# Message and node-value chunks scattered to dst order as they are made, instead of stored in src order and gathered later

## The diff under test

The message stage and both expansions now scatter each 128 chunks from SBUF straight to their places in dst order, by two indirect DMAs of GpSimd for a group; in the message stage these stand in GpSimd's queue seven groups behind the gathers that feed it. The three sums stages load their chunks in order by one plain DMA of SyncE for a group. The lists of chunk numbers are made the other way round. `msg_rows` serves all three stages, is zeroed in full by 122 DMAs of ScalarE's queue ahead of the lists, and `val_rows` is gone. `msg_out` and `val_out` have four buffers instead of two. In the sums, VectorE reads the two addresses of `acc` after the first comparison instead of before it, and makes each addition after the next comparison.

```diff
-            def gather_rows(l, table, width):
...
-                    for h in range(2):
-                        gather(got[g % 4][:, h, 0:CH * width], table,
-                               dst_idx[:, 2 * g + h:2 * g + h + 1]).then_inc(got_rows[g % 4], 16)
+            LAG = 7
+            for g in range(G + LAG):
+                if g < G:
...
+                        gather(xs_buf[g % 4][:, h, :, :].rearrange("p t c -> p (t c)"), xd_rows,
+                               src_idx[:, 2 * g + h:2 * g + h + 1]).then_inc(xd_got[g % 4], 16)
+                if g >= LAG:
+                    j = g - LAG
+                    pool.wait_ge(msgs_ready, j + 1)
+                    pool.wait_ge(pieces_copied, j + 1)
+                    for h in range(2):
+                        scatter(dst_idx[:, 2 * j + h:2 * j + h + 1],
+                                msg_out[j % 4][:, 0, h * CH:(h + 1) * CH, :].rearrange("p t c -> p (t c)")).then_inc(msg_stored[j % 4], 16)
+            for l in range(2):
...
+                for g in range(G):
+                    for h in range(2):
+                        pool.wait_ge(val_copied[l], 2 * g + h + 1)
+                        scatter(dst_idx[:, 2 * g + h:2 * g + h + 1],
+                                val_out[g % 4][:, h, :, :].rearrange("p t c -> p (t c)")).then_inc(val_stored[l][g % 4], 16)
# SyncE: loads in place of stores
+            def load_rows(l, i, q, warm=True):
+                if warm:
+                    sp.wait_ge(pacc2_ready[l], i * 8 + (2 * q - 6))
+                sp.dma_start(got[q][:, :, :], msg_v[:, bass.ds(i * 8 + 2 * q, 2), :]).then_inc(got_rows[q], 16)
# ScalarE, expansion
-                            act.wait_ge(val_stored[l][q % 2], i * 32 + 16 * (q // 2))
-                        act.activation(val_out[q % 2][:, h, :, :], ps_val[q % 2 * 2 + h], ACT.Copy).then_inc(val_copied[l], 1)
+                            act.wait_ge(val_stored[l][q], i * 32)
+                        act.activation(val_out[q][:, h, :, 0:3 * D], ps_val[q % 2 * 2 + h], ACT.Copy).then_inc(val_copied[l], 1)
# VectorE, sums
-                    if warm > 0:
-                        at = [acc_at(i, q - 1, h, 2) for h in range(2)]
                     for k in range(3):
                         t = slice(cuts[k], cuts[k + 1])
                         last = lanes(lane_hot2[s][:, t, :], rel[:, t, :], t.stop - t.start)
-                        if k < 2 and warm > 0:
-                            dve.wait_ge(pacc2_ready[l], i * 8 + (2 * q + k - 1))
-                            add_at(i, q - 1, k, at[k], ps_sum[(q - 1) % 2 * 2 + k], acc2_added[l])
-                    last.then_inc(lhot2_ready[l], 1)
+                        if k == 2:
+                            last.then_inc(lhot2_ready[l], 1)
+                        if k == 0 and warm > 0:
+                            at = [acc_at(i, q - 1, h, 2) for h in range(2)]
+                        if k > 0 and warm > 0:
+                            h = k - 1
+                            dve.wait_ge(pacc2_ready[l], i * 8 + (2 * q + h - 1))
+                            add_at(i, q - 1, h, at[h], ps_sum[(q - 1) % 2 * 2 + h], acc2_added[l])
```

More of the change, by code:

```diff
@@ L93, in gnn_kernel @@
         src_byte = dram("src_byte", [LW, CH * P], U8)
-        msg_rows = dram("msg_rows", [ZERO + P, CH * RW], BF16)
-        val_rows = dram("val_rows", [ZERO + P, CH * 3 * D], BF16)
+        msg_rows = dram("msg_rows", [ZERO, CH * RW], BF16)
         ident = sb("ident", [P, P])
@@ L206, in gnn_kernel @@
         put_src = sb("put_src", [P, NW], I32, of=pb)
-        put_dst = sb("put_dst", [P, NW], I32, of=pb)
         val_src = sb("val_src", [P, NW], of=pb)
@@ L272, in gnn_kernel @@
         apart = sb("apart", [P, FAR_TILES, 2 * P], BF16, of=pe_)
-        msg_out = [sb(f"msg_out{k}", [P, 2, 2 * CH, RW], BF16, of=pe_) for k in range(2)]
+        msg_out = [sb(f"msg_out{k}", [P, 2, 2 * CH, RW], BF16, of=pe_) for k in range(4)]
         rel_st = [sb(f"rel_st{k}", [P, 2 * CH, 2], BF16, of=pe_) for k in range(2)]
@@ L286, in gnn_kernel @@
         wide_tab2 = [sb(f"wide_tabb{k}", [P, 2, 6 * D], BF16, of=pf) for k in range(2)]
-        val_out = [sb(f"val_out{k}", [P, 2, CH, 3 * D], BF16, of=pf) for k in range(2)]
+        val_out = [sb(f"val_out{k}", [P, 2, CH, RW], BF16, of=pf) for k in range(4)]
         node_h = sb("node_h", [P, NBP, D], of=pf)
@@ L370, in gnn_kernel @@
         pacc_ready, acc_added = sem("pacc_ready"), sem("acc_added")
-        msg_stored = [sem(f"msg_stored{k}") for k in range(2)]
+        msg_stored = [sem(f"msg_stored{k}") for k in range(4)]
         got_rows = [sem(f"got_rows{k}") for k in range(4)]
@@ L380, in gnn_kernel @@
         val_copied = [sem(f"val_copied{l}") for l in range(2)]
-        val_stored = [[sem(f"val_stored{l}_{k}") for k in range(2)] for l in range(2)]
+        val_stored = [[sem(f"val_stored{l}_{k}") for k in range(4)] for l in range(2)]
         parts_ready = [sem(f"parts_ready{l}") for l in range(3)]
@@ L408, in gnn_kernel @@
         xd_v = xd_rows.rearrange(flat).rearrange("(s e c) -> e s c", e=P, c=COLS * XW)
-        msg_v = msg_rows[0:ZERO, :].rearrange("(s p) c -> p s c", p=P)
-        val_v = val_rows[0:ZERO, :].rearrange("(s p) c -> p s c", p=P)
+        msg_v = msg_rows.rearrange("(s p) c -> p s c", p=P)
         turn_v = src_wide_v.rearrange("(t k p) -> k t p", k=P, p=P)
@@ L438, in _ @@
                 sp.dma_start(to.rearrange("(p c) o -> p (c o)", p=P), list_keep[:, 0, :]).then_inc(lists_cleared, 16)
-            zero_b = list_keep[:, :, :].rearrange("p l c -> p (l c)").bitcast(BF16)
-            sp.dma_start(msg_rows[ZERO:ZERO + P, :], zero_b[:, 0:CH * RW]).then_inc(none_cleared, 16)
-            sp.dma_start(val_rows[ZERO:ZERO + P, :], zero_b[:, 0:CH * 3 * D]).then_inc(none_cleared, 16)
             sp.wait_ge(sorted_ready, 1)
@@ L479, in load_src @@
                 sp.dma_start(to[:, :], of[bass.ds(g * (2 * CH * P), 2 * CH * P)].partition_broadcast(P)).then_inc(got_it, 16)
[L481 to L485, removed]
             for q in range(4):
@@ L491, in _ @@
                 load_src(sw_in[q], sw_got[q], q + 4)
-            store_msgs(0, 0)
             with sp.Fori(1, LAST) as i:
@@ L496, in _, with load_all @@
                     load_src(sw_in[q], sw_got[q], i * 4 + (q + 4))
-                    store_msgs(i, q - 3)
-            for q in range(-3, 4):
-                store_msgs(LAST, q)
-            for l in range(2):
[L502 to L508, removed]
+            def load_rows(l, i, q, warm=True):
+                if warm:
+                    sp.wait_ge(pacc2_ready[l], i * 8 + (2 * q - 6))
+                sp.dma_start(got[q][:, :, :], msg_v[:, bass.ds(i * 8 + 2 * q, 2), :]).then_inc(got_rows[q], 16)
+            def load_all(l):
+                for q in range(4):
+                    load_rows(l, 0, q, warm=False)
+                with sp.Fori(1, G // 4) as i:
+                    for q in range(4):
+                        load_rows(l, i, q)
+            sp.wait_ge(p3_done, 1)
+            for k in range(4):
+                sp.wait_ge(msg_stored[k], 32 * (G // 4))
+            load_all(0)
+            for l in range(2):
                 for q in range(4):
@@ L514, in _ @@
                         load_src(sw_in2[q], sw2_got[l][q], i * 4 + (q + 4), src_byte_v)
-                        store_vals(i, q)
-                for q in range(4):
-                    store_vals(LAST, q)
+                for k in range(4):
+                    sp.wait_ge(val_stored[l][k], 32 * (G // 4))
+                load_all(l + 1)
             sp.wait_ge(out_ready, 1)
@@ L581, in _ @@
                 mark(src_list, put_src[:, b:b + 1], val_src[:, b:b + 1])
-                mark(dst_list, put_dst[:, b:b + 1], val_dst[:, b:b + 1])
+                mark(dst_list, put_src[:, b:b + 1], val_dst[:, b:b + 1])
             mark(dst_list, put_pad[:, :], val_pad[:, :])
@@ L594, in _, with scatter @@
             pool.wait_ge(wide_stored, 32)
-            for g in range(G):
-                if g >= 4:
-                    pool.wait_ge(xs_used, g - 3)
-                for h in range(2):
-                    gather(xs_buf[g % 4][:, h, :, :].rearrange("p t c -> p (t c)"), xd_rows,
-                           src_idx[:, 2 * g + h:2 * g + h + 1]).then_inc(xd_got[g % 4], 16)
-            def gather_rows(l, table, width):
+            def scatter(index, rows):
+                return pool.indirect_dma_start(out=msg_rows, out_offset=bass.IndirectOffsetOnAxis(index, 0), in_=rows, in_offset=None,
+                                               bounds_check=ZERO - 1, oob_is_err=False)
@@ new lines, in _ @@
+            LAG = 7
+            pool.wait_ge(none_cleared, 16 * (NST // 4))
+            for g in range(G + LAG):
+                if g < G:
+                    if g >= 4:
+                        pool.wait_ge(xs_used, g - 3)
+                    for h in range(2):
[8 more added lines that the diff above has]
```

(76 more changed lines are left out.)

## The program it belongs to

```python
# layer 0: one message to each end of every edge
out = x - zeros.at[src].add(msg_s) - zeros.at[dst].add(msg_d)
x = layernorm(x + relu(out))
# layers 1 and 2
def gcn_conv(h, W, b):
    msg = (h @ W)[row] * norm[:, None]
    return segment_sum(msg, col, num_segments=N) + b
h = tanh(gcn_conv(x, W1, b1)); h = tanh(gcn_conv(h, W2, b2))
x = layernorm(x + h)
```

## Baseline

| what | us |
|---|---|
| median of three runs | 8823.36 |
| profiled execution / its span | 8822.51 / 8820.8 |
| message stage, about 2498 to 5145 | 2647 |
| sums 0, 5161 to 5942 (DVE / ACT / POOL busy) | 781 (575.5 / 652.1 / 527.0) |
| expansion 1, 5987 to 6600 (DVE / ACT / POOL busy) | 613 (587.3 / 339.1 / 0) |
| sums 1, 6600 to 7364 (DVE / ACT / POOL busy) | 764 (584.2 / 577.3 / 582.6) |
| expansion 2, 7391 to 8018 (DVE / ACT / POOL busy) | 627 (597.4 / 344.2 / 0) |
| sums 2, 8018 to 8783 (DVE / ACT / POOL busy) | 765 (576.9 / 571.8 / 529.0) |

### Profiler output for the unedited kernel

The page is one execution under the profiler, slowest core; times in us unless marked ns, Lnnn a source line. Parts: engine busy times, 40 slices in busy tenths (PEclk is TensorE's granted clock), DMA queues, the critical chain, the costliest instruction groups (busy, mean ns, idle before and its releaser), DMA issues.

```text
span 8820.8 us, 312539 instructions
## 1 busy us (share of the span) xinstructions
PE 5565.4 (63%) x115811; PEld 4953.6 (56%) x116055; DVE 7162.8 (81%) x11568; ACT 5313.0 (60%) x12211; POOL 3565.7 (40%) x2803
## 2 busy tenths in 40 slices
PE   7970000899879989999898954445554444554443
PEld 5760000888867777777777754434554444554443
DVE  6777993444479999999999987779997778998777
ACT  4640000222258888888888878874557775556776
POOL 4501004778723333333333346660007772004765
PEclk9999999899977778777777755555555555555555
DMA  3000000899933333333333322245662225663224
GB/s 45 13 2 15 0 18 21 315 336 337 333 122 102 106 102 105 104 104 105 103 106 103 106 63 65 65 58 149 180 178 67 65 65 102 178 178 107 64 64 54
DMA packets 524396, 971.25 MB, mean 110 GB/s; under 512 B 134852, under 2 KB 349060, under 8 KB 507156
## 3 DMA queue, kind: packets, MB, share of 16 engines
q1 hardware_dynamic: 376532, 717.71, 24.9%
q0 software_dynamic: 127872, 252.39, 13.1%
q10 hardware_dynamic: 19904, 0.13, 0.2%
HBM read 684.63 MB, written 285.30 MB: 110 GB/s over the span
## 4 chain that ended last, share of the span: by engine, by line
DVE 31%; issue 21%; PE 15%; DMA 11%; POOL 9%; DVEq 6%; ACTq 4%; ACT 3%; SPq 0%; POOLq 0%
POOL got L555 8%; DMA val_rows<-val_out 5%; PE ps L1067 4%; PE ps L904 4%; DVEq L1535 4%; DMA dw_in<-dst_wide 4%; PE ps L961 4%; ACTq L859 3%; DVE lane_hotb L1531 3%; DVE acc L1540 3%; DVE keys L1309 2%; DVE keys L1310 2%; DVE whole L1624 2%; DVE mirr L1628 2%; DVE low L1631 2%
## 5 line engine op out<-in xcount | busy, mean ns | idle before, releaser
L1531 DVE TENSOR_TENSOR lane_hotb<-rel_all,iota_b 128x1024 bf16<-128x1024 bf16 (+1 forms) x2196 | 1605.5, 731 | 551.6 <-issue 412.0
L1067 PE MATMUL ps<-got,lane_hotb 128*128 128x48 bf16 x23424 | 1067.4, 215 | 1230.9 <-DVE lane_hotb L1531 1149.5
L555 POOL DMA_INDIRECT got<-val_rows,dst_idx x976 | 1111.6, 1139 | 1730.0 <-DMA val_rows<-val_out 1354.3
L1067 PEld LDWEIGHTS ps<-got,lane_hotb 128*128 128x128 bf16 x23424 | 973.5, 118 | 1324.8 <-DVE acc L1540 1237.8
L555 POOL DMA_INDIRECT xs_buf<-xd_rows,src_idx x488 | 871.5, 1786 | 1812.6 <-DVE mirr L1628 1666.7
L1735 DVE TENSOR_SCALAR wide_hotb<-sw_inb,slot_id 128x2048 bf16<-128x2048 uint8 x976 | 1190.7, 1281 | 55.5 <-DMA sw_inb<-src_byte 46.5
L1101 PE MATMUL ps<-wide_tabb,wide_hotb 128*128 128x48 bf16 x15616 | 711.8, 215 | 554.7 <-DVE wide_hotb L1735 327.2
L671 ACT ACTIVATE row_tab<-parts 128x192 bf16 x128 | 46.4, 363 | 1609.2 <-DVE xd_out L1477 909.5
L1101 PEld LDWEIGHTS ps<-wide_tabb,wide_hotb 128*128 128x128 bf16 x15616 | 649.2, 118 | 617.4 <-issue 444.7
L822 ACT ACTIVATE apartb<-iota_b,rel_negb 128x256 bf16<-128x256 bf16 x2196 | 956.0, 498 | 33.3
L1040 PEld LDWEIGHTS ps<-w2c,hid 128*128 128x128 f32 x7808 | 951.5, 199 | 13.5
(11 more groups left out here) (356 smaller groups left out, 10841.6 us busy)
## 6 DMA issues: line engine op xcount, KB each, us to landing
dw_in<-dst_wide SPq DMA_DIRECT2D x128, 1312.0 KB
xd_rows<-xd_out SPq DMA_DIRECT2D x128, 984.0 KB
sw_in<-src_wide SPq DMA_DIRECT2D x244, 512.0 KB, 4.6
sw_inb<-src_byte SPq DMA_DIRECT2D x488, 256.0 KB, 3.9
val_rows<-val_out SPq DMA_DIRECT2D x488, 192.0 KB, 2.5
msg_rows<-msg_out SPq DMA_DIRECT2D x244, 200.0 KB, 2.4
got<-val_rows,dst_idx POOLq DMA_INDIRECT x976
src_key<-chunk_keys,src_idx POOLq DMA_INDIRECT x488
```

The costliest lines, as they stand in the source:

```text
L555: return pool.indirect_dma_start(out=into, out_offset=None, in_=table, in_offset=bass.IndirectOffsetOnAxis(index, 0))
L1067: last = mm(ps_sum[q % 2 * 2 + h][:, half * 3 * D:(half + 1) * 3 * D], lane_hot2[s][:, h * CH + t, half * P:(half + 1) * P], got[q % 4][:, ...
L1531: return v.tensor_tensor(to.rearrange("p t (j k) -> p t j k", k=2), rel.unsqueeze(2).to_broadcast(shape), iota_b[:, :].rearrange("p (j k) ...
```

## Measured

Run time went up by 5.5%.

The changed kernel takes 9316.52 us (median of eight runs, 9299.63 to 9321.89) against 8826.85 us in the same rounds: 1.0552 times as long, 95% interval 1.0541 to 1.0564. It is slower by 490 us. The profiled span grew by 492.9 us, from 8820.8 to 9313.7.

A forecast was written before the change was run, and what follows sets the result against it. GpSimd's gathers were taken to pace the sums, and scatters stalled by VectorE's comparisons to pace the changed expansions. From 8823 us, 281 saved in the sums and 517 lost in the expansions gave 9060 us, range 8610 to 9420.

The forecast's parts named there:

- The loss in the expansions: In both expansions: GpSimd's scatters stall at VectorE's one-source comparisons, 3.6 us a group, 517 us lost in all.
- The gain in the sums: In the three sums stages: without GpSimd's gathers, groups take 2.7, 2.7 and 2.9 us, saving 281 us of 2310.
- What was to be hidden: In the sums: VectorE's 0.55 us of issue before the first comparison, mostly hidden by reading the addresses later.
- ScalarE's chain: In the sums without gathers: ScalarE's work binds at about 2.6 us a group, 2.9 in the first sums.
- Nothing lost elsewhere: Message stage: GpSimd idle most of 10.8 us a group, two more scatters cost nothing; zeroing lies beside the sort.
- The way to a faster kernel that the prediction named: Expansions: comparisons from uint8 don't hold GpSimd up, 2.7 us a group, 8620 us in all; faster given 0.28.

## Afterwards

### Why the prediction was right in its direction and short in size

**Main cause: shown.** The kernel is 490 us slower because the expansions' scatters meet VectorE's one-source comparisons, which hold GpSimd up. The scatters take 1.58 us each instead of 0.97, GpSimd becomes the pace of the expansions at 3.79 us a group instead of 2.6, and the two expansions lose 590 us. With comparisons that take as long but read their operand from PSUM (and write half as many elements) the scatters took 0.97 us and the kernel 8726 us; with the comparisons cut to 2 columns it took 8728 us. Both are 590 us under the changed kernel and 1% faster than the kernel before.

**The loss in the expansions** was forecast in this way at 3.6 us a group and 517 us in all. It measured 3.79 and 3.82 us, and 590. The mechanism held, with VectorE left waiting in turn (604 us idle ahead of its comparisons); only the size was 73 us short. The Trainium skill ("SBUF — State Buffer", section "SBUF: two separate sides") says that the descriptors of a DMA from GpSimd's queue can't be written while VectorE holds the port pair that it shares with GpSimd, and that such a DMA stays blocked until about 115 ns after VectorE's end. This trace agrees: of the 600 scatters that took more than 1.2 us, 473 ended about 0.12 us after a comparison's end.

**The gain in the sums** is the step that failed: "In the sums GpSimd sets the pace", so that without gathers they would take 2.7 to 2.9 us a group and 281 us be saved (its three stage times add up to 285). It measured 109. In the stretch that was read the gathers did follow each other with only 0.30 us of issue, but VectorE, with its comparisons, additions and 0.55 us of address reads, needed the same 3.0 us. With the gathers gone and the old order of VectorE put back, the three sums took 2276.6 us against 2272.8 before: nothing won.

The trace of the kernel before already showed it, over whole stages. These are waits in its first, second and third sums stage (engine, tile, line <- what ended the wait: us in all, times, longest us; PE is TensorE, L1067 its matmuls, L1531 VectorE's comparisons, L555 GpSimd's gathers):

```profile
PE ps L1067 <- DVE lane_hotb L1531: 415.7, 243, 2.3
POOL got L555 <- PE ps L1067: 165.1, 237, 1.0
```
```profile
PE ps L1067 <- DVE lane_hotb L1531: 346.7, 220, 1.9
...
PE ps L1067 <- DMA got<-val_rows,dst_idx: 51.1, 24, 8.5
...
POOL got L555 <- PE ps L1067: 12.1, 13, 1.3
```
```profile
PE ps L1067 <- DVE lane_hotb L1531: 387.1, 237, 2.1
...
PE ps L1067 <- DMA got<-val_rows,dst_idx: 18.8, 7, 9.1
...
POOL got L555 <- PE ps L1067: 124.6, 185, 1.1
```

In all three TensorE waited for VectorE's tables, and little or not at all for gathers. In the first and third the gathers themselves waited for TensorE to free their buffers, so GpSimd had time to spare; only in the second, from which the forecast read its rows, did they hardly wait.

**What was to be hidden** was not: "the later address reads should mostly hide". VectorE still stood idle for 398 us, 0.54 us a group, behind the first comparison, and with the reads taken out the kernel was 264 us faster, 0.36 us a group. The new order of additions and reads was worth 110 us (with the old order put back the kernel took 9427 us), so the three sums won 109 us and not 281. **ScalarE's chain**, forecast to bind at 2.6 us, was not reached; without the reads it bound at 2.48.

**Nothing lost elsewhere** held: with two more scatters a group in the message stage, and 122 DMAs of zeros beside the sort, the first matmul of the sums came 7.3 us later.

Both misses pulled the forecast the same way: the loss was 73 us more and the gain 172 us less than in the sum, which, with 12 us more in the rest of the span, turned +237 into +490. The way to a faster kernel that the prediction named, comparisons that don't hold GpSimd up, was real: without the hold the time was 8726 us, where 8620 was named. The gap of 106 us is the 172 us that the sums did not give, less about 78 that the expansions were to cost and did not: they took 1266.5 us against 1266.9 before.

### What to carry to other kernels

Before work is moved to GpSimd's indirect DMAs, look at what VectorE does in the stage that receives them, and price them by rows where they meet that kind of operation, not by their time alone. An engine that runs without pauses in a short stretch need not set a stage's pace: add up the other engine's own cycle from its rows, issue included, and look over the whole stage at who waited for whom. A wait for a landing can be the shadow of a late start: here it fell from 721.6 to 138.0 us without any change to buffers or DMAs.

### What was not expected of the hardware

- A two-source comparison of 16-bit SBUF operands, nearly as long as the one-source one (1220 ns against 1281), also held scatters up, though less: 1.26 us on average, up to 2.03, against 0.97 with the operand from PSUM. The Trainium skill ("SBUF — State Buffer", section "SBUF: two separate sides") says that an operation with two SBUF inputs takes the shared pair only against a GpSimd operation that reads SBUF. That fits if a scatter reads SBUF early in its work: nearly all the scatters that were held ended 0.85 us after the comparison in which they had begun, so that they waited in about the first 0.12 us of their 0.97. What they do there no run shows.
- Two address reads of VectorE left it idle for 0.54 us a group on average behind a comparison of 0.82 us, and for 0.55 us or more ahead of it: the comparison that runs meanwhile covers little of them.
